# An attention and mixture-of-experts kernel whose experts' weights are split into fp16 parts on GpSimd, with two buffers for raw and for split weights

## The chip, the cores and the metric

One core of a Trainium2 chip runs the whole program. The metric is the device time of one execution in microseconds (us), as the median of several runs; the kernel before takes 1779.79 us (three runs, 1779.57 to 1782.44).

Engines in what follows: TensorE (PE, its weight loads PEld), VectorE (DVE), ScalarE (ACT), GpSimd (POOL) and SyncE (SP), which issues nearly all DMAs.

## The reference

```python
x = hidden_states                                    # [2, 1024, 512] fp32
xn = layernorm(x)
s = attention(xn)      # 16 heads of 32, causal, ALiBi bias slope * (key - query); qkv and output projections
g = silu(moe(xn))      # 32 experts, top 8 of a softmax router, renormalised
#   each expert: (silu(x @ w_gate) * (x @ w_up)) @ w_down, w_gate and w_up [512, 192], w_down [192, 512]
return x + s * g
```

All inputs are fp32. The kernel does its large matrix products as sums of fp16 products: each operand is written as a high fp16 part and a low one (the rest), and three of the four products are added up. So every expert's weights have to be scaled by SW = 64 and split into a high and a low part before they are used.

## The kernel before, in words

The kernel has three long stages. First (to about 270 us) it transposes and splits x and the projection weights, computes the router and the list of which token goes to which expert, and the projections. Then comes **attention** (about 277 to 880 us), in which this change lies. Last come the experts (to about 1675 us) and the output.

**Attention** runs over 32 pairs of head and batch, here "heads", numbered n; a loop over g takes four of them at a time (`four_heads`, l = 0 to 3). For each of them the kernel first computes the scores with the queries as rows, only for their row maxima (`scores` on TensorE, L670; `row_max` on VectorE, L1208, which reads the scores from PSUM and the ALiBi bias from SBUF). From the maxima VectorE builds extra rows for the query operand (`make_rows`, L1216 to L1227: six small operations, each waiting for the one before). TensorE transposes them (`shift_rows`, L679), ScalarE copies them under the queries (`rows_under_q`, L874). Then TensorE computes the scores with the keys as rows (`scores_t`, L691 and L694, steps j = 0 to 7), ScalarE takes the exponential (`softmax`, L896), and TensorE multiplies with the values (`values`, L707). VectorE copies the result out of PSUM (`take_output`, L1244). The maxima and rows of head n + 1 are made while head n goes through its eight steps: `shift_rows(n + 1)` stands in TensorE's order before step 6 of head n, and `row_max` for k = 0 of head n + 2 at the end of VectorE's turn.

**The experts' weights** are prepared beside it, one expert per head, since there are 32 of each. SyncE loads an expert's raw fp32 weights (`load_weights`, L454 to L461, 1280 KB in five DMAs). ScalarE casts them with the scale to the high part (`split_hi`, L891: four operations, behind softmax steps 3 to 6). VectorE subtracts to get the low part (`split_lo`, L1238: four operations, behind `make_rows`). SyncE stores both parts to DRAM (`store_weights`, L467, 1280 KB) and loads the next expert. There is one buffer for raw weights and one for split ones, both in the memory that xT_all used before. In the expert stage three slots in the same memory take the split weights again (L480 for the first expert, L508 for the others).

**The order** is written out by hand for each engine, and each engine goes through its instructions strictly in order; semaphores connect them. In SyncE's order a head has: wait for the head's last scores, load queries and keys of the head four further on (`load_head`, L440 and L443), store the split weights, load the next raw weights, store the head's output (`store_head`, L449 and L450, after a wait for `take_output`). GpSimd has only the causal mask of the bias (`affine_select`, L1446) in this stage, once for every two heads, and then waits for the last heads to begin the experts' gathers (L1456, L1459).

## Time and profile before

| | |
|---|---|
| median of three runs | 1779.79 us |
| profiled execution, from the first to the last instruction | 1773.9 us |
| busy PE, DVE, ACT, POOL | 1408.0, 993.8, 687.7, 577.3 us |
| attention, 297 to 890 us: busy PE, DVE, ACT, POOL | 476.8, 356.2, 314.8, 21.9 us of 593 |
| the same stretch: granted TensorE clock, DMA share | 0.99, 0.56 |
| L891 (high part, ScalarE) | 128 of 730 ns, 93.4 us |
| L1238 (low part, VectorE) | 128 of 822 ns, 102.4 us |

The profile was taken of one execution on the chip. Times are in us, unless marked ns; L12 is line 12 of the kernel. A row in order of time gives the start, the duration, the engine, the line, what it writes and reads, and in brackets how long the engine stood idle before it and what released it. Rows with SPq are DMAs that SyncE issued: their time is that of the issue, not of the transfer. No engine is busy all of the attention stage; its length is set by who waits for whom. The page gives the profiled execution only its span, so times are reckoned on that and brought to the median by their difference.

### The profile page before, as it was taken

What the parts mean: (1) busy time and instruction counts of PE and PEld (TensorE: products, weight loads), DVE (VectorE), ACT (ScalarE), POOL (GpSimd) and SP (SyncE); (2) the same over time, 40 slices, a digit from 0 to 9 for tenths busy, and PEclk for the clock granted to TensorE, in tenths of its full rate; (3) what the DMA queues carried; (4) which work ended last, traced back from release to release, by engine and by line L of the source; (5) the groups of instructions that cost most, each with busy time, mean ns of one, the idle gap of its engine ahead of it and who ended that gap; (6) DMA issues with size and microseconds to landing.
All of it is one profiled execution on the core that took longest, in us unless ns stands there. A gap on an engine that the chain in (4) does not pass through costs nothing.

```text
span 1773.9 us, 33037 instructions
## 1 busy us (share of the span) xinstructions
PE 1408.0 (79%) x7752; PEld 635.7 (36%) x7753; DVE 993.8 (56%) x2322; ACT 687.7 (39%) x1253; POOL 577.3 (33%) x733
## 2 busy tenths in 40 slices
PE   4488995788888888888688888888888888898566
PEld 2333331222222222222244444444444444444222
DVE  5499994666666665666444444444444434444387
ACT  2443202555455554645433333333333333333221
POOL 2443200000000000000146666666666656566400
PEclk9999996999999999999989999999999989999888
DMA  6272102554646556464687777777777767755676
GB/s 203 98 264 77 48 0 70 177 179 151 196 151 185 170 173 182 149 197 143 208 272 166 167 167 190 171 164 167 166 167 167 166 160 166 185 106 106 102 210 197
DMA packets 145035, 283.11 MB, mean 160 GB/s; under 512 B 17360, under 2 KB 75472, under 8 KB 136304
## 3 DMA queue, kind: packets, MB, share of 16 engines
q1 hardware_dynamic: 109168, 198.89, 35.1%
q0 software_dynamic: 35840, 83.91, 24.8%
q8 instruction: 11, 0.18, 0.0%
q14 instruction: 16, 0.13, 0.0%
HBM read 168.51 MB, written 114.03 MB: 159 GB/s over the span
## 4 chain that ended last, share of the span: by engine, by line
issue 28%; POOL 17%; PE 16%; DMA 15%; DVE 9%; SPq 8%; ACT 3%; POOLq 2%; DVEq 1%; ACTq 0%
PE bank L707 8%; DMA xT_all<-in_L_ffn_w_down_dram 6%; POOL y_sum L1474 6%; DMA y_sum<-scratch,idx_y 6%; POOL scratch L1459 5%; POOL idx L1456 4%; DVE o_all L1164 3%; PE bank L598 3%; PE bank L670 2%; ACT scratch L896 2%; POOL idx_y L1469 2%; SPq L458 1%; SPq L456 1%; SPq L443 1%; SPq L440 1%
## 5 line engine op out<-in xcount | busy, mean ns | idle before, releaser
L598 PE MATMUL bank<-xT_all,scratch 128*128 x2400 | 490.5, 348 | 11.1 <-DMA xT_all<-w_parts 10.7
L707 PE MATMUL bank<-scratch 128*33 128x512 f32 (+3 forms) x768 | 296.3, 495 | 64.1 <-ACT scratch L896 45.4
L1295 DVE TENSOR_SCALAR scratch<-bank,slot_w 128x512 f32<-128x512 f32 x160 | 120.0, 750 | 357.5 <-DMA y_sum<-scratch,idx_y 352.1
L1474 POOL DMA_INDIRECT y_sum<-scratch,idx_y x160 | 257.1, 1607 | 175.0 <-POOL idx_y L1469 116.3
L1208 DVE CUSTOM_DVE_ANT_0 scratch<-bank,scratch 128x1024 f32<-128x1024 f32 (+7 forms) x256 | 188.9, 755 | 179.0 <-PE bank L670 178.6
L598 PEld LDWEIGHTS bank<-xT_all,scratch 128*128 128x128 f16 x2400 | 230.3, 100 | 143.9 <-issue 28.3
L896 ACT ACTIVATE scratch<-bank,k_bias 128x1024 f32<-128x1024 f32 (+7 forms) x256 | 185.0, 735 | 213.2 <-PE bank L691 211.7
L1459 POOL DMA_INDIRECT scratch<-x_parts,idx x160 | 162.3, 1014 | 133.4 <-POOL idx L1456 121.1
L1446 POOL TENSOR_SCALAR_AFFINE_SELECT scratch<-scratch 128x1024 f32<-128x1024 f32 x16 | 16.7, 1042 | 566.6 <-ACT scratch L870 566.6
L946 ACT ACTIVATE scratch<-scratch 128x128 f16<-128x128 f32 x160 | 49.7, 311 | 381.4 <-DVE scratch L1276 381.4
L936 ACT ACTIVATE scratch<-bank 128x1024 f16<-128x1024 f16 x160 | 162.8, 1018 | 38.1 <-PE bank L748 35.5
L1456 POOL COPY idx<-tok_idx 128x1 int32 (+1 forms) x160 | 119.2, 745 | 91.2 <-PE bank L694 51.7
L1238 DVE SCALAR_TENSOR_TENSOR xT_all<-xT_all 128x512 f16<-128x512 f32 (+1 forms) x128 | 102.4, 822 | 55.7 <-ACT xT_all L891 55.0
L767 PE MATMUL bank<-identh,scratch 128*128 128x128 f16 x480 | 54.7, 224 | 91.1 <-DVE scratch L1282 90.7
L707 PEld LDWEIGHTS bank<-scratch 128*33 128x33 f32 x768 | 64.0, 109 | 172.5 <-ACT scratch L896 115.1
L748 PE MATMUL bank<-identh,scratch 128*128 128x128 f16 x1280 | 105.2, 229 | 18.9 <-DMA scratch<-x_parts,idx 10.9
L891 ACT ACTIVATE xT_all<-xT_all 128x512 f16<-128x512 f32 (+1 forms) x128 | 93.4, 730 | 56.8 <-DMA xT_all<-in_L_ffn_w_down_dram 56.8
L748 PEld LDWEIGHTS bank<-identh,scratch 128*128 128x128 f16 x1280 | 77.0, 102 | 60.3 <-issue 57.8
L1164 DVE SCALAR_TENSOR_TENSOR o_all<-scratch,o_all 128x480 f16<-128x480 f32 x128 | 96.6, 815 | 0.0
L598 PE MATMUL bank<-xT_all,wT 128*128 128x512 f16 x384 | 88.0, 386 | 5.7 <-ACT scratch L863 5.7
L598 PE MATMUL bank<-wT,scratch 128*128 128x512 f16 x192 | 54.2, 443 | 44.8 <-DVE scratch L1336 44.8
L941 ACT ACTIVATE scratch<-bank 128x192 f32<-128x192 f32 x160 | 52.5, 328 | 94.9 <-PE bank L598 94.8
(169 smaller groups left out, 1704.2 us busy)
## 6 DMA issues: line engine op xcount, KB each, us to landing
w_parts<-xT_all SPq DMA_DIRECT2D x32, 1280.0 KB, 5.8
xT_all<-w_parts SPq DMA_DIRECT2D x32, 1280.0 KB, 7.3
xT_all<-in_L_ffn_w_gate_dram SPq DMA_DIRECT2D x32, 384.0 KB, 6.5
xT_all<-in_L_ffn_w_up_dram SPq DMA_DIRECT2D x32, 384.0 KB, 7.1
y_sum<-scratch SPq DMA_DIRECT2D x4, 2176.0 KB, 16.5
qk_parts<-scratch SPq DMA_DIRECT2D x64, 128.0 KB, 1.8
xT_all<-in_L_ffn_w_down_dram SPq DMA_DIRECT2D x32, 256.0 KB, 6.8
xT_all<-in_L_ffn_w_down_dram SPq DMA_DIRECT2D x64, 128.0 KB, 5.6
```

The source lines that it names most:

```text
L598: ins = pe.matmul(o, aT(i), b(j), start=first and k == 0, stop=last and k == 2, **kw)
L707: ins = pe.matmul(bank[0:HD + 1, 6 + half, a - half * 512:512], v_cur[l % 2][:, j, :], pr[j % 2][:, a - j * P:z - j * P], start=(j == 0), ...
L748: ins = pe.transpose(t[:, c, :], xg[q][:, c * P:(c + 1) * P], identh[:, :])
L896: act.activation(pr[j % 2][:, 0:S - j * P], bank[:, 2 + 2 * (j % 2):4 + 2 * (j % 2), :].rearrange("p a k -> p (a k)")[:, 0:S - j * P], ACT ...
L936: act.activation(xb[s].rearrange("p c q -> p (c q)"), bank[:, s, :].bitcast(F16), ACT.Copy).then_inc(xb_ok, 1)
L1164: ins = dve.scalar_tensor_tensor(out=rhs[s][:, q, :].rearrange("p (j b) -> p j b", j=3), in0=iota3, scalar=blk_f[:, bass.ds(i * 4 + q, 1)] ...
L1208: dve.tensor_tensor_reduce(tb[:, at_:at_ + keys], s_[:, 0:keys], alibi[hh][:, S - keys:S], -1.0 / SS, 3.0e38, ALU.add, ALU.min, mn[:, i:i ...
L1238: ins = dve.scalar_tensor_tensor(out=to, in0=raw, scalar=SW, in1=h, op0=ALU.mult, op1=ALU.subtract)
L1295: dve.tensor_scalar(ysb[s], bank[:, 4 + s, :], slot_w[:, bass.ds(g2 * 2 + s, 1)], None, ALU.mult)\
L1456: pool.tensor_copy(idx1[q][:, :], tok_idx[:, bass.ds(b, 1)]).then_inc(ix_ok, 1)
L1459: pool.indirect_dma_start(xg[q], None, x_tab, bass.IndirectOffsetOnAxis(ap=idx1[q][:, :].bitcast(U32), axis=0))\
L1474: pool.indirect_dma_start(y_sum[s], bass.IndirectOffsetOnAxis(ap=idx_y[s][:, :].bitcast(U32), axis=0), ysb[s], None, compute_op=ALU.add).t ...
```

## The change

The four operations of `split_hi` on ScalarE and the four of `split_lo` on VectorE are gone. GpSimd does the whole split with five instructions for an expert (`split_weights`): it multiplies the 2560 raw fp32 columns by 64 in place, casts them to the high part in two pieces (1536 and 1024 columns), and subtracts for the low part in the same two pieces. Raw and split weights have two buffers each, taken by expert in turn; the raw ones now lie in o_all, the memory of x (`xfree`), which is free in this stage. Semaphores wraw_ld and w_st are doubled with them.

SyncE's order changes with it: at the beginning of a head's turn the raw weights of expert n + 1 are loaded, once expert n - 1 has been split (`w16_lo`); then come the head loads, the store of expert n's split weights, and the head's output.

```diff
@@ load and store of the weights (SyncE)
-            def load_weights(e):
+            def load_weights(e, i):
 ...
+            def store_weights(e, i):
                 sp.wait_ge(w16_lo, e + 1)
+                sp.dma_start(w_tab[bass.ds(e, 1), :, :].rearrange("e p f -> p (e f)"), w16[i]).then_inc(w_st[i], 16)
 
             def four_heads(g, tail):
                 for l, (hh, b) in enumerate(PAIR):
+                    n = g * NL + l
+                    last = tail and l == NL - 1
+                    if not last:
+                        sp.wait_ge(w16_lo, n)
+                        load_weights(n + 1, (l + 1) % 2)
                     if not tail:
-                        sp.wait_ge(st_full, g * (NL * QT) + (l + 1) * QT)
+                        sp.wait_ge(st_full, n * QT + QT)
                         load_head(g + 1, l)
-                    store_weights(g * NL + l)
-                    if not (tail and l == NL - 1):
-                        load_weights(g * NL + (l + 1))
-                    else:
-
-                        sp.wait_ge(w_st, E * 16)
+                    store_weights(n, l % 2)
+                    if last:
+                        for i in range(2):
+                            sp.wait_ge(w_st[i], E // 2 * 16 + 16)
                         sp.dma_start(wslot[:, 0, :], w_tab[0:1, :, :].rearrange("e p f -> p (e f)")).then_inc(w_ld, 16)
                     store_head(g * 2 + hh, b)
@@ ScalarE
-            def split_hi(e, k):
 ...
-                act.activation(to, raw, ACT.Copy, scale=SW).then_inc(w16_hi, 1)
@@ VectorE
-            def split_lo(e):
 ...
-                    ins = dve.scalar_tensor_tensor(out=to, in0=raw, scalar=SW, in1=h, op0=ALU.mult, op1=ALU.subtract)
-                ins.then_inc(w16_lo, 1)
@@ GpSimd
+            def split_weights(g, l):
+
+                e, i = g * NL + l, l % 2
+                pool.wait_ge(wraw_ld[i], g * 160 + (l // 2 * 80 + 80))
+                pool.sem_inc(raw_seen, 1)
+                pool.wait_ge(w_st[i], g * 32 + (l // 2 * 16 + 16))
+                pool.sem_inc(raw_seen, 1)
+                pool.tensor_scalar(raws[i], raws[i], SW, 1.0, ALU.mult, ALU.mult).then_inc(w16_sc, 1)
+                pool.wait_ge(w16_sc, e + 1)
+                pool.sem_inc(raw_seen, 1)
+                pool.tensor_scalar(w16_gu[i][:, :, 0, :], raw_gu[i], 1.0, 1.0, ALU.mult, ALU.mult)
+                pool.tensor_scalar(w16_d[i][:, :, 0, :], raw_d[i], 1.0, 1.0, ALU.mult, ALU.mult).then_inc(w16_hi, 1)
+                pool.wait_ge(w16_hi, e + 1)
+                pool.tensor_tensor(w16_gu[i][:, :, 1, :], raw_gu[i], w16_gu[i][:, :, 0, :], ALU.subtract)
+                pool.tensor_tensor(w16_d[i][:, :, 1, :], raw_d[i], w16_d[i][:, :, 0, :], ALU.subtract).then_inc(w16_lo, 1)
+
+            for hh in range(2):
+                mask_bias(hh, hh)
+            with pool.Fori(0, H // 2 - 1) as g:
+                for l, (hh, b) in enumerate(PAIR):
+                    split_weights(g, l)
+                    if b == 1:
+                        mask_bias(g * 2 + (hh + 2), hh)
+            for l in range(NL):
+                split_weights(H // 2 - 1, l)
```

The first place is SyncE, from the head loads of one head to those of the next (ISA rows are waits and addresses; w_parts is the DRAM table of split weights, in_L_ffn_... are the raw weights). Before:

```order
L443 DMA scratch<-qk_parts 32x1024 x2
L466 REGISTER_ALU
L467 ISA
L467 DMA w_parts<-xT_all 128x5120
L454 ISA
L454 DMA xT_all<-in_L_ffn_w_gate_dram 128x4x192
L456 DMA xT_all<-in_L_ffn_w_up_dram 128x4x192
L458 DMA xT_all<-in_L_ffn_w_down_dram 128x512
L461 ISA
L461 DMA xT_all<-in_L_ffn_w_down_dram 64x512 x2
L448 REGISTER_ALU
L449 ISA
```

And after:

```order
L453 DMA scratch<-qk_parts 32x1024 x2
L477 ISA
L477 DMA w_parts<-xT_all 128x5120
L458 ISA
L459 ISA
L459 DMA o_sums<-scratch 32x1024
L460 ISA
L460 DMA o_dens<-scratch 1x1024
L464 ISA
L464 DMA o_all<-in_L_ffn_w_gate_dram 128x4x192
L466 DMA o_all<-in_L_ffn_w_up_dram 128x4x192
L468 DMA o_all<-in_L_ffn_w_down_dram 128x512
```

The raw loads have moved from directly behind the store of the weights to behind the store of the head's output, whose wait is for VectorE's output copy in the next head; they are for an expert one further on.

The second place is VectorE, from the end of `make_rows` to the output copy. Before:

```order
L1227 TENSOR_TENSOR rows<-rows_f,rows 128x64
L1237 ISA
L1238 SCALAR_TENSOR_TENSOR xT_all<-xT_all 128x4x192
L1237 REGISTER_ALU
L1238 SCALAR_TENSOR_TENSOR xT_all<-xT_all 128x4x192
L1237 REGISTER_ALU
L1238 SCALAR_TENSOR_TENSOR xT_all<-xT_all 128x512
L1237 REGISTER_ALU
L1238 SCALAR_TENSOR_TENSOR xT_all<-xT_all 128x512
L1203 REGISTER_ALU
L1204 ISA
L1208 ISA scratch,mn<-bank,scratch 128x1024
```

And after:

```order
L1224 CAST rows<-rows_f 128x64
L1225 REGISTER_ALU
L1226 TENSOR_TENSOR rows<-rows_f,rows 128x64
L1202 REGISTER_ALU
L1203 ISA
L1207 ISA scratch,mn<-bank,scratch 128x1024
```

The last row of `make_rows` is followed at once by the next row maximum; the rows of `make_rows` themselves are the same.

The third is GpSimd in the loop over heads, where before it had only the mask (o_all holds the raw weights, xT_all the split ones). After, for one head with a mask behind it:

```order
L1441 TENSOR_SCALAR o_all<-o_all 128x2560
L1442 REGISTER_ALU
L1444 TENSOR_SCALAR xT_all<-o_all 128x4x384
L1445 TENSOR_SCALAR xT_all<-o_all 128x2x512
L1447 TENSOR_TENSOR xT_all<-o_all,xT_all 128x4x384
L1448 TENSOR_TENSOR xT_all<-o_all,xT_all 128x2x512
L1429 ISA
L1431 AFFINE_SELECT scratch<-scratch 128x1024
```

Five instructions per head come ahead of the mask.

## Rows read from the trace of the kernel before

**Rows 1.** The waits of 297 to 880 us: us in total, times, longest.
```profile
ACT xT_all L891 <- DMA xT_all<-in_L_ffn_w_down_dram: 56.8, 30, 3.6
```

**Rows 2.** VectorE in order of time: start us, us, then idle before and releaser.
```profile
312.62 1.21 DVE L1244 COPY scratch<-bank 33x1024 f32<-33x1024 f32 x1
...
878.66 1.22 DVE L1244 COPY scratch<-bank 33x1024 f32<-33x1024 f32 x1
```

**Rows 3.** All engines, one head of the attention stage, in order of time.
```profile
551.37 1.23 DVE L1208 CUSTOM_DVE_ANT_0 scratch<-bank,scratch 128x1024 f32<-128x1024 f32 x1 [0.72 <-PE bank L670]
...
552.24 0.38 SPq L467 DMA_DIRECT2D w_parts<-xT_all  x1
...
552.52 1.21 DVE L1244 COPY scratch<-bank 33x1024 f32<-33x1024 f32 x1
...
552.80 0.40 SPq L454 DMA_DIRECT2D xT_all<-in_L_ffn_w_gate_dram  x1
...
557.70 0.37 SPq L449 DMA_DIRECT2D o_sums<-scratch  x1
...
562.19 1.27 PE L707 MATMUL bank<-scratch 128*33 128x128 f32 x4
...
562.95 0.28 DVE L1217 SCALAR_TENSOR_TENSOR rows_f<-q_off,slope,mn 128x64 f32<-128x64 f32 x1
562.97 0.84 ACT L891 ACTIVATE xT_all<-xT_all 128x768 f16<-128x768 f32 x1 [2.01 <-DMA xT_all<-in_L_ffn_w_down_dram]
563.26 0.22 DVE L1221 CAST rows<-rows_f 128x64 f16<-128x64 f32 x1
...
564.03 0.27 DVE L1227 TENSOR_TENSOR rows<-rows_f,rows 128x64 f16<-128x64 f32 x1
...
564.76 1.05 PE L707 MATMUL bank<-scratch 128*33 128x512 f32 x2 [0.98 <-ACT scratch L896]
...
565.74 0.62 PE L679 MATMUL bank<-identh,rows 128*24 128x128 f16 x8
...
569.92 1.22 DVE L1208 CUSTOM_DVE_ANT_0 scratch<-bank,scratch 128x1024 f32<-128x1024 f32 x1 [0.72 <-PE bank L670]
569.94 1.04 POOL L1446 TENSOR_SCALAR_AFFINE_SELECT scratch<-scratch 128x1024 f32<-128x1024 f32 x1 [35.70 <-ACT scratch L870]
```

**Rows 4.** ScalarE and TensorE in order of time, at the stage's end.
```profile
873.88 0.84 ACT L891 ACTIVATE xT_all<-xT_all 128x768 f16<-128x768 f32 x1 [3.14 <-DMA xT_all<-in_L_ffn_w_down_dram]
...
887.88 4.00 PE L598 MATMUL bank<-xT_all,scratch 128*128 x12 [6.87 <-DMA xT_all<-w_parts]
```

**Rows 5.** GpSimd by operation and form: busy us, mean ns | idle before.
```profile
L1424 POOL TENSOR_TENSOR scratch<-scratch 128x512 f16<-128x512 f32 x16 | 18.1, 1153 | 54.1 <-ACT scratch L852 54.1
L1446 POOL TENSOR_SCALAR_AFFINE_SELECT scratch<-scratch 128x1024 f32<-128x1024 f32 x16 | 16.7, 1042 | 566.6 <-ACT scratch L870 566.6
...
L1372 POOL TENSOR_SCALAR_AFFINE_SELECT ident<-ident 128x128 f32<-128x128 f32 x1 | 0.3, 287 | 0.2 <-POOL ident L1370 0.2
```

**Rows 6.** GpSimd and VectorE in order of time, 94 to 128 us.
```profile
94.92 1.16 POOL L1429 TENSOR_TENSOR scratch<-scratch 128x512 f16<-128x512 f32 x1 [1.28 <-ACT scratch L867]
...
95.36 1.00 DVE L1079 TENSOR_SCALAR o_all<-scratch 128x512 f16<-128x512 f32 x1
...
126.28 0.27 DVE L1138 CAST o_all<-scratch 128x128 f16<-128x128 f32 x1
126.29 1.21 POOL L1429 TENSOR_TENSOR scratch<-scratch 128x512 f16<-128x512 f32 x1 [0.15 <-ACT scratch L867]
126.41 1.23 DVE L1139 TENSOR_SCALAR o_all<-o_all 128x128 f16<-128x128 f32 x1
```

**Rows 7.** SyncE's first weight loads, and their time to landing.
```profile
283.57 0.43 SPq L454 DMA_DIRECT2D xT_all<-in_L_ffn_w_gate_dram  x1
...
285.14 1.21 SPq L461 DMA_DIRECT2D xT_all<-in_L_ffn_w_down_dram  x2
...
DMA to landing us min/median/max: 4.1/4.3/4.4
```

More of the change, by code:

```diff
@@ L86, in attention_times_moe_kernel @@
         wbuf = xT_all[:, :, :, :, :].rearrange("p i c t q -> p (i c t q)")
-        wraw = wbuf[:, 0:8192].bitcast(F32)
-        wg_raw, wu_raw = (wraw[:, i * C * I:(i + 1) * C * I].rearrange("p (c i) -> p c i", c=C) for i in range(2))
-        wda_raw, wdb_raw = (wraw[:, 2 * C * I + i * D:2 * C * I + (i + 1) * D] for i in range(2))
-        w16 = wbuf[:, 8192:8192 + NW]
-        w16_gu = w16[:, 0:WD].rearrange("p (c j q) -> p c j q", c=C, j=2)
-        w16_d = w16[:, WD:NW].rearrange("p (a j d) -> p a j d", a=2, j=2)
         wslot = wbuf[:, 0:WSLOTS * NW].rearrange("p (s f) -> p s f", s=WSLOTS)
@@ L212, in attention_times_moe_kernel @@
         assert at <= NT * D
+        NRAW = 2 * C * I + 2 * D
+        raws, raw_gu, raw_d, w16, w16_gu, w16_d = [], [], [], [], [], []
+        for i in range(2):
+            raw = xfree[:, i * NRAW:(i + 1) * NRAW]
+            raws.append(raw)
+            raw_gu.append(raw[:, 0:2 * C * I].rearrange("p (c q) -> p c q", c=C))
+            raw_d.append(raw[:, 2 * C * I:NRAW].rearrange("p (a d) -> p a d", a=2))
+            w_ = wbuf[:, i * 8192:i * 8192 + NW]
+            w16.append(w_)
+            w16_gu.append(w_[:, 0:WD].rearrange("p (c j q) -> p c j q", c=C, j=2))
+            w16_d.append(w_[:, WD:NW].rearrange("p (a j d) -> p a j d", a=2, j=2))
+        assert 2 * NRAW <= NT * D
         eq = v_flat[:, 0:NT * K * E].rearrange("p (t k e) -> p t k e", t=NT, k=K)
@@ L223, in attention_times_moe_kernel @@
             ks.append(wbuf[:, 8192 + (5 + i) * S:8192 + (6 + i) * S])
-        assert 5 * S >= 4 * (C * I + D) and 5 * S >= NW
+        assert 5 * S >= NW
         tb, at = carve(at, [P, S])
@@ L315, in attention_times_moe_kernel @@
         rden_st = sem("rden_st")
-        wraw_ld = sem("wraw_ld")
+        wraw_ld = [sem(f"wraw_ld{i}") for i in range(2)]
         w16_hi = sem("w16_hi")
+        raw_seen = sem("raw_seen")
+        w16_sc = sem("w16_sc")
         w16_lo = sem("w16_lo")
-        w_st = sem("w_st")
+        w_st = [sem(f"w_st{i}") for i in range(2)]
         x_hi = sem("x_hi")
@@ L386, in _ @@
                 sp.sem_inc(x16_st[s], 16)
-            sp.sem_inc(w_st, 16)
+            for i in range(2):
+                sp.sem_inc(w_st[i], 16)
             for i in range(4):
@@ L475, in four_heads @@
-                    if not (tail and l == NL - 1):
-                        load_weights(g * NL + (l + 1))
-                    else:
-                        sp.wait_ge(w_st, E * 16)
+                    store_weights(n, l % 2)
+                    if last:
+                        for i in range(2):
+                            sp.wait_ge(w_st[i], E // 2 * 16 + 16)
                         sp.dma_start(wslot[:, 0, :], w_tab[0:1, :, :].rearrange("e p f -> p (e f)")).then_inc(w_ld, 16)
@@ L487, in _ @@
                 load_head(0, l)
-            load_weights(0)
+            load_weights(0, 0)
             with sp.Fori(0, H // 2 - 1) as g:
@@ L498, in _ @@
             sp.wait_ge(o_out, HEADS + 1)
-            sp.wait_ge(w_st, E * 16 + 16)
             def load_slot(g, s):
@@ L1440, in _, with mask_bias @@
             no_key = pool.to_reg(-1.0e9 * SS)
-            with pool.Fori(0, H // 2) as g:
-                for hh in range(2):
-                    pool.wait_ge(slope_rel, g * 2 + (hh + 1))
-                    pool.sem_inc(slope_seen, 1)
-                    pool.affine_select(out=alibi[hh], in_=alibi[hh], compare_op=ALU.is_ge, fill=no_key,
-                                       base=S - P, pattern=[[-1, S]], channel_multiplier=1).then_inc(alibi_ok, 1)
+            def mask_bias(h, hh):
+                pool.wait_ge(slope_rel, h + 1)
+                pool.sem_inc(slope_seen, 1)
+                pool.affine_select(out=alibi[hh], in_=alibi[hh], compare_op=ALU.is_ge, fill=no_key,
+                                   base=S - P, pattern=[[-1, S]], channel_multiplier=1).then_inc(alibi_ok, 1)
+            def split_weights(g, l):
[21 more added lines that the diff above has]
+                split_weights(H // 2 - 1, l)
             def gather(g4, q):
```

34 lines of the change are left out of this document (8 added, 26 removed).

## The prediction

> **What bounds the kernel now.** I read four views, in this order. First the waits of the attention stage (297 to 880 us) [rows 1]: ScalarE stood 56.8 us in 30 waits for the last transfer of an expert's raw weights. Then the start of the output copy in the first and last head [rows 2]: 312.62 and 878.66, 31 steps apart, so a head takes 566.04/31 = 18.26 us. Third, one head in order of time [rows 3]. I count from its first row maximum (551.37, "into the head" below); the next head begins at 569.92. At 11.6 us into it ScalarE takes the first weight split (562.97, after 2.01 us of waiting for the transfer); only behind it come the value copy and softmax, and TensorE's values step starts at 564.76 although the one before had ended at 562.19 + 1.27 = 563.46. Last, the end of the stage [rows 4].
>
> So the head's period is set by a loop: scores done, SyncE's head loads, the store, the raw loads from 552.80, landing, split on ScalarE, softmax, values. Beside it, and almost as long, runs a second chain: row maxima on VectorE, the small operations of make_rows (562.95 to 564.30), the eight transposes on TensorE (565.74), rows under q, the last two softmax steps, the next head. make_rows now ends 1.4 us before TensorE takes it up.
>
> **What the change removes.** Per head four activations on ScalarE (0.84 us for the large ones) and four operations on VectorE, behind make_rows, which nobody waits for. With the transfer wait gone, softmax runs as soon as TensorE's scores are there. TensorE then goes values (ends 563.46), one step of scores (I take 0.4), values 1.05, and reaches the transposes at about 564.9 rather than 565.74: 0.85 us saved in this head, which waited 2.01 us for its transfer, less where that comes sooner (the mean wait is 56.8/30 = 1.9); I take 0.6, and 0.2 more at the last softmax, which no longer stands behind a split. A head without anything in its place would take 18.26 − 0.8 = 17.45 us.
>
> **What it adds on GpSimd.** Five instructions per expert: a scaling of 2560 fp32 columns in place (A), casts of 1536 and 1024 columns (B, C), subtractions of 1536 and 1024 (D, E). The trace has no such scaling on GpSimd. The nearest one-input operation is the mask: 1042 ns for 1024 columns and 287 ns for 128 [rows 5], so 0.843 ns a column and 0.18 us fixed: A 2.34, B 1.47, C 1.04 us. The subtraction of 512 columns took 1153 ns [rows 5], so D is 3.10 to 3.46 and E 2.13 to 2.31 with and without a fixed part; I take 3.28 and 2.22. Sum 10.35 us per head. If one-input operations cost as much per column as subtractions (the upper bound, 2.25 ns) the sum is 17.3 us. Either way GpSimd by itself keeps up: no bound by its own busy time.
>
> **What it shares with VectorE.** The other rows of GpSimd beside VectorE show a cost [rows 6]. A VectorE TENSOR_SCALAR of 512 columns issued at 95.36, in a GpSimd subtraction that ran from 94.92 to 96.08, took 996 ns and ended 0.28 us after it: it had waited for all of it. One of 128 columns, fp32 into fp16 with a step of three, took 1226 ns (126.41 to 127.64, the subtraction ran to 127.50). Between them a CAST with a broadcast input ran beside the same subtraction in 266 ns, unhindered. And the row maximum (one PSUM, one SBUF input) at 569.92 ran its usual 1.22 us beside the mask at 569.94 [rows 3]. So some VectorE operations wait for the whole GpSimd instruction, others not at all; for an operation of make_rows the cost lies between nothing and the rest of the instruction that is running.
>
> The Trainium skill, page "SBUF — State Buffer", section "SBUF: two separate sides", has this as an exclusive lock on a shared pair of ports, held for a whole instruction, against GpSimd operations that read SBUF: it meets VectorE operations with two SBUF inputs or in a two-port mode. By that rule, the rows agree. "Advanced Engine Details and Errata", "VectorE Performance Modes", asks for source and destination in SBUF and even outer dimensions for a two-port mode; the two casts of make_rows would qualify, so by this rule five operations of it are hit, without it three.
>
> In the attention stage only make_rows has such operations: L1217, L1223 and L1227 with two SBUF inputs, and the casts L1221 and L1225, whose form (fp32 into fp16 with a step of three) is that of the 1226 ns row. I take all five as hit. Their own times are 0.28, 0.22, 0.22, 0.22, 0.27 us [rows 3] (the middle three alike).
>
> **Do they meet?** GpSimd begins when the raw weights land. In the new order SyncE stores the weights at about 1.0 us into the head (552.24 is 0.9 now), then waits for the output copy, which ends at 2.36 (552.52 + 1.21), issues the two output stores (0.37 us for the first; I take 1.0 for both with their gaps) and then the raw loads of the expert after next: first issue at 3.5 us. How long to land: unhindered, at the start of the stage, the loads were issued from 283.57, the last by 285.14 + 0.6, and landed 4.1 to 4.4 us after their issue [rows 7], 6.5 us in all: 10.0 us into the head. In the loop now, with the 1.28 MB store 0.56 us in front, ScalarE had them 10.2 us after the first issue: that would be 13.7. Now the store is 2.5 us in front, 2 us more than then, so by that row 11.7. The ends are 10.0 and 13.7; I take 11.0, between the unhindered time and 11.7. make_rows asks for its first shared operation at 562.95, 11.6 us in. So A (11.0 to 13.3) is running when make_rows begins.
>
> From then on they alternate: when A ends, L1217 runs 0.28 us while B already waits; L1221, 50 ns after it, finds B running, and so on. End of make_rows: 11.0 + A 2.34 + 0.28 + B 1.47 + 0.22 + C 1.04 + 0.22 + D 3.28 + 0.22 + E 2.22 + 0.27 = 22.6 us into the head, against 12.93 now. TensorE's queue has the transposes next and everything of the head behind them, so they start at 22.65. From there to the next head it takes 569.92 − 565.74 = 4.2 us, less 0.2 for the last softmax: 4.0. Period 26.65 us, 8.4 more than now. The loads hang on the start of the head, so the next head meets it again: no drift out of it.
>
> **The sum.** 31 heads make rows for a next one: 31 × 8.35 = +259 us. At the end the last head loses its transfer wait of 3.14 us (873.88) [rows 4], and the expert stage, whose first matmul waited 6.87 us for its weights (887.88) because their load stands behind the last split, can begin earlier; together 3 to 7.6 us, I take 5. Profiled execution: 1773.9 + 259 − 5 = 2028. The median of the runs is 1779.8, 5.9 above the span of 1773.9: **2034 us**.
>
> **Rivals.**
> 1. *Only the operations with two inputs are hit.* L1221 and L1225 slip through as the broadcast cast did. L1217 ends at 13.62, L1223 waits for B (15.3), L1227 for C: 16.6. Period 20.7, +2.4 × 31 = +75: 1850 us. The same size comes if GpSimd is slow to restart after its own wait, so that two small operations fit in a gap, or if the weights land between 12 and 12.6. For it: the casts' 223 ns fit one column per 1.04 ns as well. Against: L1227, with the same output, takes 268, so a cast at that rate should too.
> 2. *They don't meet* (the faster side). If the weights land after 12.93 us, make_rows is done, and the split (to about 24, so 6.5 into the next head) is over before the next. Then the period is 17.45: −0.8 × 31 − 5 = −30: 1750 us, 1740 with the most at the end. For it: 10.2 us from first issue to use in the loop. Against: that was with the store right in front. It decides within 1.9 us of landing time, which makes it a real case.
> 3. *The weights land between 11.6 and 11.9*: L1217 slips in, four operations are hit by A to D; end 20.8, period 24.9: 1980 us. It belongs to the likeliest case and bounds it below.
> 4. *GpSimd far slower per column* (the upper bound above): the same chain with 17.3 us of splits, period some 33.6: about 2250 us.
> 5. *No gain, no loss*: the loss in make_rows happens to be about 0.8 us, or ScalarE was not what held the head.
>
> **Chances.** Five or four operations hit 0.48, own range 1975 to 2065; rival 1 (1790 to 1900) 0.25; rival 2 0.20; rival 4 and between 0.05; rival 5 0.02. Faster by over 0.2% (about what a measurement of this kernel can tell) 0.21, within it 0.02, slower 0.77. Cases of both signs hold much of the chance, and less than 0.2 may be left out, so the range goes from 1740 to 2065.
>
> **What would show it.** In the changed kernel's trace: make_rows' operations of 1 to 3.5 us instead of 0.22 to 0.28, each ending just after a GpSimd instruction; the first scaling starting 10 to 11.6 us into the head; TensorE's transposes waiting for VectorE's rows; a head of about 26.6 us; row maxima and the output copy unchanged at 1.22 and 1.21 us; ScalarE with no wait for weights. Casts of 223 ns beside long GpSimd instructions mean rival 1; a scaling that starts after 13 us means rival 2. I am wrong altogether if small operations run at their old times under a running GpSimd instruction.

## The result, and the profile after

The changed kernel takes 1929.55 us (median of four runs, 1905.86 to 1939.47), the kernel before, run beside it, 1780.93 us (1779.57 to 1782.44): a ratio of 1.079 (95% interval 1.073 to 1.086), so slower by about 8%. The slowest of the changed kernel's four runs counts as a slow run and is left out of the ratio, here and in experiment 9. The forecast was 2034 us with a range of 1740 to 2065. The sign, the place and the kind of mechanism are those of the likeliest case. The size was forecast 105 us too high: the time lies below that case's own range (1975 to 2065) and above that of rival 1 (1790 to 1900). The profiled execution of the changed kernel has a span of 1924.4 us, 150.5 more than before.

In the changed kernel's lines `row_max` is L1207, `make_rows` L1215 to L1226, the output copy L1232, the transposes L691, the scores L703 and L706, the values L719; the five GpSimd instructions A to E are L1441, L1444, L1445, L1447 and L1448.

First the waits, as in [rows 1]. The waits of the changed kernel, 297 to 1030 us: us in total, times, longest.

```profile
POOL o_all L1441 <- DMA o_all<-in_L_ffn_w_down_dram: 355.0, 30, 15.7
...
PE bank L691 <- DVE rows L1226: 142.2, 31, 6.6
```

ScalarE's wait for a transfer is gone, as it should be. In its place TensorE waits 142 us, in 31 pieces, for the last row of `make_rows`. GpSimd's 355 us of waiting for the weights cost nothing: it has nothing else to do.

Then GpSimd by operation and form, same stretch (busy us, mean ns, idle before). The scaling, which had no row before, and the other four against the estimates from [rows 5]:

```profile
L1447 POOL TENSOR_TENSOR xT_all<-o_all,xT_all 128x1536 f16<-128x1536 f32 x32 | 98.9, 3091 | 2.7
L1441 POOL TENSOR_SCALAR o_all<-o_all 128x2560 f32<-128x2560 f32 x31 | 72.4, 2335 | 355.0 <-DMA o_all<-in_L_ffn_w_down_dram 355.0
L1448 POOL TENSOR_TENSOR xT_all<-o_all,xT_all 128x1024 f16<-128x1024 f32 x32 | 68.0, 2126 | 0.0
L1444 POOL TENSOR_SCALAR xT_all<-o_all 128x1536 f16<-128x1536 f32 x31 | 45.7, 1474 | 5.9 <-POOL o_all L1441 5.9
L1445 POOL TENSOR_SCALAR xT_all<-o_all 128x1024 f16<-128x1024 f32 x31 | 32.4, 1046 | 0.0
```

Now one head in order of time, GpSimd, VectorE and TensorE of the changed kernel, to be laid beside [rows 3]. The head begins at 642.58, so the scaling starts 11.3 us into it.

```profile
653.88 2.33 POOL L1441 TENSOR_SCALAR o_all<-o_all 128x2560 f32<-128x2560 f32 x1 [9.98 <-DMA o_all<-in_L_ffn_w_down_dram]
656.39 1.47 POOL L1444 TENSOR_SCALAR xT_all<-o_all 128x1536 f16<-128x1536 f32 x1 [0.19 <-POOL o_all L1441]
657.83 1.05 POOL L1445 TENSOR_SCALAR xT_all<-o_all 128x1024 f16<-128x1024 f32 x1
658.96 3.09 POOL L1447 TENSOR_TENSOR xT_all<-o_all,xT_all 128x1536 f16<-128x1536 f32 x1
662.00 2.12 POOL L1448 TENSOR_TENSOR xT_all<-o_all,xT_all 128x1024 f16<-128x1024 f32 x1
...
654.30 1.97 DVE L1216 SCALAR_TENSOR_TENSOR rows_f<-q_off,slope,mn 128x64 f32<-128x64 f32 x1
656.31 0.22 DVE L1220 CAST rows<-rows_f 128x64 f16<-128x64 f32 x1
656.57 1.37 DVE L1222 TENSOR_TENSOR rows_f<-rows_f,rows 128x64 f32<-128x64 f32 x1
657.97 0.98 DVE L1224 CAST rows<-rows_f 128x64 f16<-128x64 f32 x1
658.98 3.18 DVE L1226 TENSOR_TENSOR rows<-rows_f,rows 128x64 f16<-128x64 f32 x1
...
662.22 1.03 PE L691 MATMUL bank<-identh,rows 128*24 128x128 f16 x8 [6.27 <-DVE rows L1226]
```

Read it by the ends. L1216 ends at 656.27, 0.06 us after A (656.21). L1222 ends at 657.94, 0.08 after B; L1224 at 658.95, 0.07 after C; L1226 at 662.16, 0.11 after D. Four operations that take 0.22 to 0.28 us alone have each lasted as long as the GpSimd instruction beside them. L1220 has not: it was issued in the 0.19 us in which GpSimd stood idle, waiting for its own scaling to be written, and kept its 0.22 us.

A head that starts 43.8 us earlier (598.78) shows the second pattern. Here the scaling starts at 11.84, and L1216 is ahead of it:

```profile
610.62 2.35 POOL L1441 TENSOR_SCALAR o_all<-o_all 128x2560 f32<-128x2560 f32 x1 [11.75 <-DMA o_all<-in_L_ffn_w_down_dram]
613.16 1.48 POOL L1444 TENSOR_SCALAR xT_all<-o_all 128x1536 f16<-128x1536 f32 x1 [0.19 <-POOL o_all L1441]
614.61 1.04 POOL L1445 TENSOR_SCALAR xT_all<-o_all 128x1024 f16<-128x1024 f32 x1
...
610.50 0.28 DVE L1216 SCALAR_TENSOR_TENSOR rows_f<-q_off,slope,mn 128x64 f32<-128x64 f32 x1
610.82 2.23 DVE L1220 CAST rows<-rows_f 128x64 f16<-128x64 f32 x1
613.08 0.23 DVE L1222 TENSOR_TENSOR rows_f<-rows_f,rows 128x64 f32<-128x64 f32 x1
613.34 1.37 DVE L1224 CAST rows<-rows_f 128x64 f16<-128x64 f32 x1
614.75 1.01 DVE L1226 TENSOR_TENSOR rows<-rows_f,rows 128x64 f16<-128x64 f32 x1
...
615.82 1.03 PE L691 MATMUL bank<-identh,rows 128*24 128x128 f16 x8 [3.66 <-DVE rows L1226]
```

With the slip one place further on, only B and C are left to hit. `make_rows` ends 17.0 us into the head instead of 19.6. Thirty of the 31 heads that make rows for a next one (the last of them left out), sorted by this pattern; times from the start of the head, means:

```
scaling starts   heads   held by          make_rows ends   transposes to next head   head
up to 11.65       15     A, B, C, D            19.6                 5.3             25.0
11.65 to 12.02     6     A, B, C               17.0                 5.5             22.5
11.96 to 12.21     6     A, B                  16.2                 5.2             21.4
12.08 to 12.53     3     A                     15.1                 4.2             19.3
```

(The first row includes the first head, whose scaling starts at 8.7, and whose rows so meet C, D and E. The borders overlap because the first operation of `make_rows` does not always come at the same point: after the first head it starts 11.57 to 11.74 us into a head in the trace, in the last two heads of the table at 11.5.) The kernel before had 18.37 us in the last column, and that difference is nearly the whole result. The table also offers a reason why four runs of this kernel spread over 34 us and four of the kernel before over 3: a scaling that starts 0.1 us later can save a head 2.5 us. The one other trace of this kernel (experiment 9) fits: its profiled execution is 13.5 us shorter (1910.9), its 30 heads fall into the rows as 14, 6, 5 and 4 with one that meets no GpSimd instruction, and these heads with the next take 10.4 us less (707.2 against 717.7).

One thing had not been forecast at all. TensorE's transposes take 1.03 us in most heads here, 0.62 in [rows 3]. The windows of the same second head (stretch, its length, busy time and instructions of PE, PEld, DVE, ACT, POOL; then the granted TensorE clock as a share of full speed, DMA share, GB/s):

```profile
614.00:616.00 2.00, 0.18 (x3) 0.18 (x4) 1.73 (x2) 0.00 (x0) 1.92 (x3) 0.89 0.00 0
616.00:618.00 2.00, 2.00 (x12) 0.89 (x10) 0.00 (x0) 1.09 (x2) 2.00 (x1) 0.50 0.00 0
618.00:620.00 2.00, 2.00 (x9) 0.52 (x8) 0.00 (x0) 0.76 (x2) 2.00 (x2) 0.75 0.00 0
620.00:622.00 2.00, 1.46 (x9) 0.65 (x8) 1.39 (x3) 1.04 (x2) 0.91 (x1) 1.00 0.50 125
```

TensorE had stood nearly idle from 612.16 to 615.82. When it was wanted again, its clock was at the lower of its two levels (0.50, 1.2 GHz), and only from 620 on is it at 2.4 GHz throughout. That lies on the path: from the transposes to the next head it took up to 5.8 us, not 4.2.

### The profile page after: what moved, and what is told of

It is laid out like the page before. It is cut to its first block, busy times and chain, and to the rows that moved or that the text cites. A ratio compares the mean times of both kernels' runs of the same rounds, so it can differ in the third digit from the quotient of the medians.

```text
span 1924.4 us, 32921 instructions
## 1 busy us (share of the span) xinstructions
PE 1460.3 (76%) x7752; PEld 653.4 (34%) x7753; DVE 1046.6 (54%) x2194; ACT 613.9 (32%) x1125; POOL 896.3 (47%) x893
## 4 chain that ended last, share of the span: by engine, by line
issue 25%; PE 24%; DVE 20%; POOL 14%; DMA 10%; SPq 2%; POOLq 2%; DVEq 1%; ACT 1%; ACTq 0%
PE bank L719 13%; DMA y_sum<-scratch,idx_y 8%; POOL y_sum L1484 5%; POOL scratch L1469 4%; PE bank L682 4%; DVE rows L1226 3%; POOL idx L1466 3%; DVE o_all L1163 3%; PE bank L610 2%; DVE rows_f L1222 2%; PE bank L703 2%; DVE rows_f L1216 2%; DVE rows L1224 2%; DVE scratch L1232 2%; PE bank L691 2%
## 5 line engine op out<-in xcount | busy, mean ns | idle before, releaser
L1207 DVE CUSTOM_DVE_ANT_0 scratch<-bank,scratch 128x1024 f32<-128x1024 f32 (+7 forms) x256 | 188.3, 754 | 313.0 <-PE bank L682 313.0
L719 PE MATMUL bank<-scratch 128*33 128x512 f32 (+3 forms) x768 | 323.2, 541 | 21.4 <-DVE scratch L1232 17.3
L1441 POOL TENSOR_SCALAR o_all<-o_all 128x2560 f32<-128x2560 f32 x32 | 74.7, 2335 | 374.0 <-DMA o_all<-in_L_ffn_w_down_dram 374.0
L691 PE MATMUL bank<-identh,rows 128*24 128x128 f16 x256 | 30.8, 296 | 144.2 <-DVE rows L1226 144.2
L1466 POOL COPY idx<-tok_idx 128x1 int32 (+1 forms) x160 | 118.3, 739 | 10.4 <-PE bank L760 10.3
L719 PEld LDWEIGHTS bank<-scratch 128*33 128x33 f32 x768 | 70.5, 117 | 132.1 <-issue 67.6
L1447 POOL TENSOR_TENSOR xT_all<-o_all,xT_all 128x1536 f16<-128x1536 f32 x32 | 98.9, 3091 | 2.7
L682 PE MATMUL bank<-scratch 96*128 96x512 f16 x192 | 57.7, 359 | 35.7 <-DVE mn L1207 24.6
```

The lines of the kernel that those rows point to most:

```text
L682: ins = pe.matmul(bank[:, a // 512 if k < QT // 2 else k % 2, 0:w], qs[l][0:AUG, i * P:(i + 1) * P], ks[l][0:AUG, a:a + w], start=True, st ...
L719: ins = pe.matmul(bank[0:HD + 1, 6 + half, a - half * 512:512], v_cur[l % 2][:, j, :], pr[j % 2][:, a - j * P:z - j * P], start=(j == 0), ...
L1207: dve.tensor_tensor_reduce(tb[:, at_:at_ + keys], s_[:, 0:keys], alibi[hh][:, S - keys:S], -1.0 / SS, 3.0e38, ALU.add, ALU.min, mn[:, i:i ...
L1466: pool.tensor_copy(idx1[q][:, :], tok_idx[:, bass.ds(b, 1)]).then_inc(ix_ok, 1)
```

## The experiments

### 1. The same split, begun behind make_rows

The changed kernel, with one more wait ahead of the scaling, so that the split of a head begins when that head's rows are done.

```diff
             def split_weights(g, l):
                 e, i = g * NL + l, l % 2
                 pool.wait_ge(wraw_ld[i], g * 160 + (l // 2 * 80 + 80))
                 pool.sem_inc(raw_seen, 1)
+                pool.wait_ge(rows_ok, g * NL + (l + 1))
+                pool.sem_inc(raw_seen, 1)
                 pool.wait_ge(w_st[i], g * 32 + (l // 2 * 16 + 16))
```

> The changed kernel, with one wait more: GpSimd begins the split of expert e only when VectorE has finished make_rows for head e (rows_ok). Theory A (small operations of make_rows wait for whole GpSimd instructions): no operation of make_rows meets a GpSimd instruction, they keep their 0.22 to 0.28 us, TensorE is never kept waiting for them, the head takes 17.45 us as worked out before: 1740 to 1760 us, faster than the kernel before. Theory B (the loss comes from SyncE's new order, the later loads or GpSimd's store being late): nothing of that changes here, the time stays at 1900 to 1940 us. Theory C (any GpSimd work beside VectorE slows it in general, the row maxima too): part of the loss stays, 1800 to 1880 us.

Measured: 1736.78 us (1734.59 to 1738.22), before 1777.61; ratio 0.977 (0.974 to 0.980). The same five instructions with the same durations, in order of time beside VectorE and TensorE:

```profile
613.52 0.28 DVE L1216 SCALAR_TENSOR_TENSOR rows_f<-q_off,slope,mn 128x64 f32<-128x64 f32 x1
...
614.61 0.27 DVE L1226 TENSOR_TENSOR rows<-rows_f,rows 128x64 f16<-128x64 f32 x1
...
615.17 2.33 POOL L1443 TENSOR_SCALAR o_all<-o_all 128x2560 f32<-128x2560 f32 x1 [6.60 <-DVE rows L1226]
...
615.25 0.62 PE L691 MATMUL bank<-identh,rows 128*24 128x128 f16 x8
```

No collision, no wait ahead of the transposes, heads of 17.09 to 17.3 us. A wait was added and the kernel became faster than both: what cost 180 to 190 us was where the split stood in time. This is the version to keep.

### 2. The five instructions made narrow

The changed kernel, where each GpSimd instruction handles only 16 columns; most of the weights stay unsplit.

```diff
-                pool.tensor_scalar(raws[i], raws[i], SW, 1.0, ALU.mult, ALU.mult).then_inc(w16_sc, 1)
+                pool.tensor_scalar(raws[i][:, 0:16], raws[i][:, 0:16], SW, 1.0, ALU.mult, ALU.mult).then_inc(w16_sc, 1)
```

(and the other four alike.)

> The changed kernel with the same five GpSimd instructions, waits, DMAs and buffers, but each instruction only 16 columns wide, so the split weights are left mostly unset. Theory A: each takes some 0.2 us, so make_rows loses at most a few tenths, head about 17.5 us, 1740 to 1760 us. Theory B (order of DMAs): 1900 to 1940 us as in the changed kernel. Theory C: as A.

Measured: 1734.33 us (one run), heads of 17.09 to 17.3 us. So loads, stores, semaphores and the order of the changed kernel are harmless; the length of the GpSimd instructions is all of the loss. And experiment 1 is within 3 us of a kernel in which the split takes next to no time.

### 3. Two buffers and the new order, the split left where it was

The buffers and SyncE's order of the changed kernel, with `split_hi` on ScalarE and `split_lo` on VectorE as before.

```diff
+            def split_hi(g, l, k):
...
+                act.activation(to, raw, ACT.Copy, scale=SW).then_inc(w16_hi, 1)
+            def split_lo(e, i):
...
+                    ins = dve.scalar_tensor_tensor(out=to, in0=raw, scalar=SW, in1=h, op0=ALU.mult, op1=ALU.subtract)
...
-                    split_weights(g, l)
```

> The other half of the change alone: two buffers for raw and for split weights and SyncE's new order, but the split again by ScalarE (four operations behind softmax steps 3 to 6) and VectorE (four behind make_rows). Theory A: the raw weights land 6 us before ScalarE wants them, so its wait of 1.9 us a head goes; the first split of 0.84 us still stands before softmax, but TensorE has a values step of 1.27 us to do meanwhile. Head 17.5 to 17.8 us, 1750 to 1765 us, faster than the kernel before. Theory B: SyncE's order costs what the changed kernel lost, 1900 us or more.

Measured: 1750.56 us (1749.53 to 1754.75), ratio 0.985 (0.982 to 0.987), heads of 17.42 to 17.78 us, no wait for a transfer on ScalarE. The change has three parts, and these runs price them: two buffers and the new order −27 us (1777.61 to 1750.56), the split off ScalarE and VectorE −14 more (to 1736.78), and the collision with `make_rows` +182 to +193 (the changed kernel took 1929.55 in its first runs and 1918.43 in later ones, below).

### 4. The collision alone, in the kernel before

The kernel before with two GpSimd multiplications a head of 2560 columns in unused memory, begun just ahead of `make_rows`. Nothing of the split, its buffers or its transfers is changed.

```diff
+                for l in range(NL):
...
+                    pool.wait_ge(s_free, g * (NL * QT) + (l + 1) * QT)
...
+                    for u in range(2):
+                        ins = pool.tensor_scalar(xfree[:, 4096 * u:4096 * u + 2560], xfree[:, 4096 * u:4096 * u + 2560], 1.0, 1.0, ALU.mult, ALU.mult)
+                    ins.then_inc(extra_ok, 1)
```

> The kernel before, with two GpSimd multiplications of 2560 fp32 columns (2.33 us each) on unused memory once per head, begun after the seventh row maximum, so just ahead of make_rows; nobody waits for them. Theory A: the first two shared operations of make_rows wait for one each, make_rows ends some 4.4 us later, of which 1.4 us is slack; the head takes 21.3 to 22.7 us: 1875 to 1917 us. Theory B: GpSimd's work is waited for by nobody, so 1780 us.

Measured: 1909.53 us (one run) against 1777.61. GpSimd, VectorE and TensorE in order of time; GpSimd's row is both multiplications, with no gap between them:

```profile
598.79 4.62 POOL L1457 TENSOR_SCALAR o_all<-o_all 128x2560 f32<-128x2560 f32 x2 [17.18 <-DVE mn L1210]
...
599.28 1.92 DVE L1219 SCALAR_TENSOR_TENSOR rows_f<-q_off,slope,mn 128x64 f32<-128x64 f32 x1
601.23 2.26 DVE L1223 CAST rows<-rows_f 128x64 f16<-128x64 f32 x1
603.52 0.23 DVE L1225 TENSOR_TENSOR rows_f<-rows_f,rows 128x64 f32<-128x64 f32 x1
...
604.36 1.03 PE L681 MATMUL bank<-identh,rows 128*24 128x128 f16 x8 [2.31 <-DVE rows L1229]
```

An operation with two SBUF inputs is held, and so is a cast with one: rival 1, in which the casts slip through, is out. Without GpSimd's 0.19 us of idle time between the instructions nothing slips. `make_rows` ends 16.9 us into the head (17.6 in every fourth, where the mask follows), and TensorE's transposes start at 17.1 on average, against 14.1 in the kernel before. A head has grown from 18.37 to 22.40 us, 31 × 4.03 = 125 of the 132 us in all: 3.0 ahead of the transposes, and 1.0 behind them (5.3 instead of 4.3), where the clock is low again.

### 5. The same place, but GpSimd only writes

As experiment 4, with memsets in place of the multiplications.

```diff
-                        ins = pool.tensor_scalar(xfree[:, 4096 * u:4096 * u + 2560], xfree[:, 4096 * u:4096 * u + 2560], 1.0, 1.0, ALU.mult, ALU.mult)
+                        ins = pool.memset(xfree[:, 4096 * u:4096 * u + 2560], 0.0)
```

> The kernel before with, ahead of make_rows of each head (the same place and the same start, about 11.4 us into the head, as in the run with two multiplications), two GpSimd memsets of 2560 fp32 columns each: they write SBUF and read nothing. If what holds VectorE is GpSimd's reading of SBUF (the rule of the Trainium skill, page 'SBUF - State Buffer', section 'SBUF: two separate sides'), make_rows keeps 0.22 to 0.28 us an operation and the time stays at 1775 to 1785. The rival is that any GpSimd instruction on SBUF, written or read, holds it: then the first operation of make_rows takes up to 2 us, the second 2.2, make_rows ends near 16.9 us into the head, and the time is 1890 to 1915 as with the multiplications.

Measured: 1871.04 us (one run) against 1775.92. Neither expectation came true. In order of time:

```profile
607.88 4.48 POOL L1457 MEMSET o_all<- 128x2560 f32 x2 [17.54 <-DVE mn L1210]
...
608.13 0.28 DVE L1219 SCALAR_TENSOR_TENSOR rows_f<-q_off,slope,mn 128x64 f32<-128x64 f32 x1
608.44 1.75 DVE L1223 CAST rows<-rows_f 128x64 f16<-128x64 f32 x1
610.22 0.22 DVE L1225 TENSOR_TENSOR rows_f<-rows_f,rows 128x64 f32<-128x64 f32 x1
610.48 1.95 DVE L1227 CAST rows<-rows_f 128x64 f16<-128x64 f32 x1
```

The two kinds of VectorE operation part company. L1219 and L1225, with two SBUF inputs, run at their own 0.28 and 0.22 us in the middle of a memset. The two casts, with one input, are each held to the end of a memset (610.19 and 612.43; the memsets end about 610.1 and at 612.36). In every head of the loop after the first it is so every time: casts 1.20 to 1.84 and 1.95 us, the two others 0.28 and 0.22 to 0.23 (the last operation, L1229, takes 1.0 us in each fourth head, held by the mask, which reads).

The Trainium skill, page "SBUF — State Buffer", section "SBUF: two separate sides", attaches the condition "only against a GpSimd op that reads SBUF" to VectorE operations with two SBUF inputs, and none to those in a two-port mode. If the two casts run in a two-port mode, as the prediction took them to, the rule read so agrees with every row here. The prediction and this expectation had put the condition on both kinds, which the page does not; in the changed kernel that makes no difference, as all five GpSimd instructions read SBUF.

### 6. The five instructions cut into seventeen

The changed kernel with A to E in pieces of 384 or 512 columns.

```diff
-                pool.tensor_scalar(w16_gu[i][:, :, 0, :], raw_gu[i], 1.0, 1.0, ALU.mult, ALU.mult)
+                for c in range(C):
+                    pool.tensor_scalar(w16_gu[i][:, c, 0, :], raw_gu[i][:, c, :], 1.0, 1.0, ALU.mult, ALU.mult)
```

> The changed kernel with the five GpSimd instructions cut into 17 of 384 or 512 columns (0.5 to 1.15 us each); the total GpSimd time of a split rises from 10.1 to about 11.5 us. Theory: a VectorE operation waits for at most the one GpSimd instruction that runs when it is issued, so each operation of make_rows costs at most one piece. With A's pieces of 0.6 us running from 11.75 us into the head, make_rows takes some 3 to 4 us instead of 4 to 8, ends at 14.5 to 15.5, and a head takes 18.5 to 19.5 us: 1785 to 1830. Rival: what counts is the total time GpSimd holds the port until its split is over, since it gets the port again at once each time: then make_rows ends as late as in the changed kernel (16 to 20 us into the head) and the time is 1910 to 1950.

Measured: 1765.23 us (1763.82 to 1768.68) against 1775.92, ratio 0.994 (0.992 to 0.996); heads of 17.1 to 19.1 us, 18.15 on average. GpSimd is busier than in the changed kernel and starts at the same point (11.8 us into the head on average), yet 1929.55 falls to 1765.23, below my own 1785 to 1830. GpSimd (its row is the five pieces of the scaling, 0.62 us each) and VectorE in order of time:

```profile
615.18 2.95 POOL L1443 TENSOR_SCALAR o_all<-o_all 128x512 f32<-128x512 f32 x5 [6.01 <-DMA o_all<-in_L_ffn_w_down_dram]
...
615.03 0.22 DVE L1220 CAST rows<-rows_f 128x64 f16<-128x64 f32 x1
615.29 0.59 DVE L1222 TENSOR_TENSOR rows_f<-rows_f,rows 128x64 f32<-128x64 f32 x1
615.91 0.56 DVE L1224 CAST rows<-rows_f 128x64 f16<-128x64 f32 x1
616.50 0.58 DVE L1226 TENSOR_TENSOR rows<-rows_f,rows 128x64 f16<-128x64 f32 x1
```

Each operation costs at most about the piece it meets (0.71 us is the longest), and comes in between two pieces although GpSimd has the next one ready. `make_rows` ends at 14.3 on average, 0.2 below my range of 14.5 to 15.5, TensorE's transposes keep their 0.62 us, and what follows them takes 3.8, not 4.0. So the unit of loss is the one instruction, not the total time of the split.

### 7. and 8. The idle time of TensorE filled

Eleven matmuls (experiment 4's kernel) or fourteen (the changed kernel), of 512 columns each, whose result nobody uses, ahead of TensorE's wait for the rows. They make no row of `make_rows` earlier.

```diff
+                pe.wait_ge(s_free, n * QT + (QT + 1))
+                for u in range(11):
+                    pe.matmul(bank[:, 1, :], identh[:, :],
+                              wT[0][:, 0, 12:16, :].rearrange("p r q -> p (r q)"), start=True, stop=True)
                 pe.wait_ge(rows_ok, n + 1)
```

> The kernel before with the two GpSimd multiplications a head (1909.5 us, clock at 0.50 to 0.65 around the transposes, transposes 1.03 us, 4.8 to 5.8 us from them to the next head) and in addition eleven matmuls of 512 columns whose result nobody uses, ahead of TensorE's wait for the rows. If the transposes and what follows are slow because TensorE stood idle while VectorE was held, the matmuls fill 2.3 us or more of that idle time, the transposes take 0.62 us again, the tail about 4.2, and the time falls by 20 to 35 us to 1872 to 1890, although TensorE has more to do. If the slower tail has another cause (the memory port itself, ScalarE), nothing is given back: 1905 to 1925.

> The changed kernel with fourteen matmuls of 512 columns whose result nobody uses ahead of TensorE's wait for the rows, so that 3.0 of the mean 4.5 us of this wait are filled. GpSimd's split and what it does to make_rows stay as they are. If part of the loss comes from the clock that falls while TensorE waits, the clock of the stage rises from 0.88 to near 1.00, the transposes take 0.62 us, the way from them to the next head 3.8 to 4.2 us instead of 4.8 to 5.8, and the time falls by 30 to 45 us against the changed kernel of the same call; the rest of the loss, some 110 us, stays. If the clock is a symptom that costs nothing by itself, the time stays within 10 us of it, or rises where the matmuls outlast the wait.

> The changed kernel once more, unaltered, as the neighbour of the run with filled idle time: 1905 to 1940 as in its first runs, granted clock 0.88 in the attention stage. Both theories expect the same of it.

Measured: experiment 7 1870.95 us (one run), 38.6 less than experiment 4 at 1909.53, though TensorE has 2.5 us a head more to do. TensorE's wait for the rows and the windows of the stage, in experiment 4 (us in total, times, longest; columns of the windows as above):

```profile
PE bank L681 <- DVE rows L1229: 85.4, 30, 3.8
...
297.00:950.00 653.00, 490.34 (x1867) 155.59 (x1866) 445.72 (x787) 293.68 (x422) 148.13 (x72) 0.88 0.45 137
```

The same in experiment 7:

```profile
PE bank L685 <- DVE rows L1233: 15.9, 26, 1.2
...
297.00:950.00 653.00, 538.16 (x2298) 176.17 (x2297) 468.52 (x830) 303.33 (x443) 157.54 (x77) 1.00 0.47 144
```

And the eleven matmuls and the transposes of one head in experiment 7, with 1.18 us of idle time left between them:

```profile
606.44 2.55 PE L680 MATMUL bank<-wT,identh 128*128 128x512 f16 x11
610.16 0.62 PE L685 MATMUL bank<-identh,rows 128*24 128x128 f16 x8 [1.18 <-DVE rows L1233]
```

The granted clock went from 0.88 to 1.00, and the transposes back to 0.62 us. So the clock fell because TensorE stood idle, and it is a real cost, about 1.2 us a head (38.6/31).

In the changed kernel the effect is smaller and less certain: 1897.83 us (1894.09 to 1922.19) against 1918.43 (1905.85 to 1939.43) for the unaltered one beside it, 21 us where 30 to 45 were expected, and the two ranges overlap. The ratios to the kernel before, 1.071 (1.063 to 1.078) and 1.076 (1.069 to 1.082), lie even closer, about 9 us apart, so the times alone do not show the effect. Head by head the two traces do. Where `make_rows` ended at about 17.0, the way from the transposes to the next head took 5.6 us unfilled and 3.8 filled, the head 22.6 and 20.9. Where it ended at 19.4 to 20.0, up to 3.5 us of idle time were left behind the matmuls, and in part of these heads the transposes still took 1.03 us (the way to the next head took 5.1 to 5.2 us on average in both). The mean over 30 heads: 5.08 us unfilled, 4.25 filled, so 0.83 × 31 = 26 us. The granted clock of the stage rose to 0.97, not to 1.00.

## Why the forecast came out as it did

**What bounds the kernel: right.** With two buffers ScalarE's wait is gone and a head without collision takes 17.42 to 17.78 us with the split left in place (experiment 3) and 17.09 to 17.3 with it on GpSimd (experiment 1). The 17.45 forecast was for the latter, 0.15 to 0.35 too long: the transposes start at 13.3, not at 13.5 (564.9), and the tail came to 3.8, not 4.0.

**What it adds: right.** A 2.34 forecast, 2.34 measured; B 1.47 and 1.47; C 1.04 and 1.05; D 3.28 and 3.09; E 2.22 and 2.13. The scaling and the casts, which had no row before, cost per column what the mask did; the subtractions came out at the bottom of their range, so they do have a fixed part.

**When the scaling starts: the first step that missed.** Forecast 11.0 us into the head, measured 11.2 to 12.5 in the regular heads, 11.58 on average with the odd ones at the stage's ends. The time from the first load to the scaling was right (7.5 forecast, 610.62 − 602.97 = 7.65 measured). What was off was the start of the loads. SyncE in the changed kernel, same head as above (start 598.78):

```profile
601.32 0.33 SPq L459 DMA_DIRECT2D o_sums<-scratch  x1
601.84 0.94 SPq L460 DMA_DIRECT2D o_dens<-scratch  x1
602.97 0.43 SPq L464 DMA_DIRECT2D o_all<-in_L_ffn_w_gate_dram  x1
```

The first load goes out at 4.2 us, not 3.5: I had given both output stores 1.0 us, they took 1.65. And the forecast had one start for all heads, where it scatters over 1.3 us: the first load goes out at 4.2 us (4.6 in every fourth head), but from there to the scaling it takes 6.8 to 8.3 us. As the first operation comes at 11.6 to 11.7, such differences decide which row of the table a head falls into. Half the heads fell into the first, with A on top of L1216, where the forecast had put all of them. Landing between 11.6 and 11.9 stood in the forecast as its case 3 and between 12 and 12.6 in its rival 1; in the run they are all there, mixed.

**The alternation: right in kind, wrong by one operation.** For the heads of the first row the forecast gave 22.6 us as the end of `make_rows`; it is 19.6 on average. Three terms were mis-sized or did not belong in the sum. L1220 was to wait for B, "50 ns after" L1216; in fact GpSimd restarts 0.19 us after A, because B waits for A to be written, and L1220 is in by then. So five operations meet at most four instructions, and in none of the regular heads is E in the sum, which the forecast had at 2.22 us. I had added each operation's own time behind the GpSimd instruction, 0.99 us for the four that were held, where it ends 0.06 to 0.11 us behind it. And D, at 3.28, was 0.19 too long. In the head shown it is 8.28 us from the start of A to the end of L1226, against 7.94 for A to D: 0.34 in all, gaps included. The gap had been named, as a variant of rival 1, but not carried into the likeliest case. [Rows 6] could have given the second term: there an operation of 512 columns ended 0.28 us behind GpSimd and one of 128 columns 0.14, and these have 64.

**The tail: missed.** 4.0 us were forecast from the transposes to the next head, 5.2 measured. The forecast let TensorE stand idle for about 9 us a head (from 13.5, the 564.9 of the forecast, to 22.65) and took the tail from a trace whose longest wait of TensorE inside the loop was 2.6 us. Experiments 4 and 7 show the difference to be the clock.

**The sum.** Forecast 31 × 8.35 = +259; its own terms give 26.65 − 18.26 = 8.39, and 18.26 is 0.1 too low for a head, because the last of its 31 steps, up to the last copy, is only 15.0 us long (863.69 to 878.66). Measured: from the first row maximum of the first colliding head (292.95 before, 293.09 after) to that of the last head (1.15 us ahead of its copy, 862.54 and 1010.77) it takes 569.6 us before and 717.7 after, so 31 × 4.78 = +148. The last head, without a collision, gains 2.3 (its transfer wait of 3.14 in [rows 4] is gone). At the end the experts' first matmul comes 3.3 us after the last copy instead of 9.2, as forecast, but at the last expert matmul only 1.6 us of it are left. From there to the end it took 6.2 us longer in this execution (110.3 against 104.1) and 106.3 in another of the same kernel; what moves it I did not settle, but without a collision it took 103.8 (experiment 1). With 0.1 at the start, 0.1 + 148.1 − 2.3 − 1.6 + 6.2 = 150.5, by which the span grew. Of the 148, some 31 × 1.0 = 31 us are the slower tail, and the rest the later rows.

The error of 105 us is smaller than the forecast's largest single one, since two of them ran against each other: the transposes were to start at 22.65 and start at 18.0 on average (31 × 4.65 = 144 us too much), and the tail was 1.2 us too short (31 × 1.2 = 37 us too little). That the time lies in the stated range says little, as the range holds times of both signs; between the ranges of the likeliest case and of rival 1, where it came out, the forecast had put no more than 0.05.

**The rivals.** That only two-input operations are hit is refuted by experiments 4 and 5; but the two variants named with it, two small operations in one gap and a landing between 12 and 12.6, came true in part of the heads. That they don't meet is what experiment 1 makes true, and its time is 1737, where I had given 1740 to 1750. That GpSimd is far slower per column is refuted by its rows, and that ScalarE was not what held the head by experiment 3.

## What to carry to other kernels

Before moving work from VectorE or ScalarE to GpSimd, do not add up busy time: look for what VectorE does at that very moment with two SBUF inputs or as a cast, and who waits for it; each such operation can last as long as the longest GpSimd instruction beside it (beside one that only writes, here the casts alone: experiment 5). Two cures were measured, and both are cheap: start the GpSimd work behind the small operations (−193 us against the changed kernel, 1737), or cut it into pieces of 0.5 to 1.2 us (−164, 1765). And when a forecast makes TensorE wait for some microseconds that it did not wait before, price the work behind the wait at the lower clock.

## What the runs showed of the hardware that was not expected

- While GpSimd only writes (memset of 2560 columns, 2.27 us), VectorE operations with two SBUF inputs run beside it at 0.22 to 0.28 us, and casts of 64 columns are held for up to 1.95 us. While it reads and writes (2.33 us), both are held.
- A held operation ends 0.06 to 0.11 us behind the GpSimd instruction, whatever its own 0.22 to 0.28 us, and between two GpSimd instructions that follow each other at once, VectorE got one held operation in each time (four or five in a row in experiment 6).
- After 2.3 us of waiting for the rows (experiment 4) TensorE's granted clock was at 0.50 from the transposes at 604.36 until 610, and the eight transposes took 1.03 instead of 0.62 us. With the 1.18 us of idle time that eleven useless matmuls left (experiment 7) it stayed at 1.00, and the whole kernel was 39 us faster for that work.
- A scaling that started 11.2 to 11.65 us into the head made a head of 25.0 us, one just after that a head of 22.5. I take this for the reason of the changed kernel's wide spread (34 us over four runs, twice), since the kernel without the collision spread over 4; it was not tested by itself.
